# ScalarE's table loads wait for the first index tile of a recommendation tower

**Profile.** One profiled execution on the slowest core, in us unless ns is written; L12 is line 12 of the kernel. 1 busy time (PEld: TensorE's weight loads), 2 busy tenths in 40 slices (PEclk: granted clock), 3 DMA queues, 4 the chain that ended last, 5 costly groups with the idle time before them and its releaser, 6 DMA issues.

```text
span 391.1 us, 8841 instructions
## 1 busy us (share of the span) xinstructions
PE 356.2 (91%) x3125; PEld 349.0 (89%) x3125; DVE 194.5 (50%) x519; ACT 162.2 (41%) x300; POOL 274.9 (70%) x279
## 2 busy tenths in 40 slices
PE   0555989999899999999999999999999999999987
PEld 0555979999799989999899989999899989999987
DVE  1488626774247640775247640775247640772213
ACT  2354474355323735245423725255423725235512
POOL 4787777777777777777777777777777777777000
PEclk9989799999999999999999999999999999999999
DMA  7999242642253322522253322632253222514030
GB/s 190 244 256 274 61 113 59 149 100 57 67 124 98 100 61 70 150 84 71 63 122 100 99 62 71 154 81 69 61 124 84 53 63 71 142 49 84 15 72 3
DMA packets 46283, 38.85 MB, mean 99 GB/s; under 512 B 32766, under 2 KB 39158, under 8 KB 46266
## 3 DMA queue, kind: packets, MB, share of 16 engines
q1 hardware_dynamic: 35390, 18.42, 19.3%
q0 software_dynamic: 8704, 17.84, 18.0%
q10 hardware_dynamic: 2172, 2.37, 2.4%
HBM read 33.06 MB, written 5.55 MB: 99 GB/s over the span
## 4 chain that ended last, share of the span: by engine, by line
POOL 60%; issue 19%; PE 7%; SPq 6%; DMA 6%; ACT 1%; POOLq 0%; ACTq 0%; DVE 0%
POOL rows L408 60%; SPq L292 5%; DMA hot_ids<-ids 3%; PE gram L743 2%; PE lookup L708 2%; DMA pair_products<-stage 1%; DMA rows<-tbl,idx 1%; DMA inter<-pair_products 1%; PE lookup L724 1%; PE mlp L767 0%; PE mlp L768 0%; PE mlp L769 0%; SPq L335 0%; PE lookup L767 0%; PE lookup L857 0%
## 5 line engine op out<-in xcount | busy, mean ns | idle before, releaser
L408 POOL DMA_INDIRECT rows<-tbl,idx x272 | 274.2, 1008 | 86.2 <-issue 82.3
L708 PE MATMUL lookup<-hot,table_high 125*128 125x256 f32 x576 | 147.7, 295 | 17.8 <-DVE table_low L582 13.7
L577 DVE TENSOR_SCALAR hot<-hot_rows 128x512 fp32r<-128x512 f16 (+1 forms) x320 | 109.8, 409 | 107.3 <-PE lookup L708 98.2
L708 PE MATMUL lookup<-hot,table_low 125*128 125x256 f32 x576 | 144.3, 289 | 0.0
L708 PEld LDWEIGHTS lookup<-hot,table_high 125*128 125x128 f32 x576 | 114.1, 198 | 19.5 <-issue 13.6
L708 PEld LDWEIGHTS lookup<-hot,table_low 125*128 125x128 f32 x576 | 114.1, 198 | 0.0
L743 PE MATMUL gram<-emb 128*104 128x104 f32 x1024 | 96.6, 255 | 1.1 <-ACT emb L280 0.6
L743 PEld LDWEIGHTS gram<-emb 128*104 128x104 f32 x1024 | 95.4, 172 | 1.6 <-issue 1.6
L472 ACT COPY stage<-gram 104x416 f32<-104x416 f32 x128 | 64.8, 506 | 31.8 <-PE gram L743 31.6
L280 ACT COPY emb<-lookup 128x512 f32<-128x512 f32 (+1 forms) x40 | 21.8, 544 | 104.6 <-PE lookup L708 101.3
L724 PE MATMUL lookup<-ident,rows 128*128 128x128 f32 x272 | 40.1, 277 | 12.7 <-ACT emb L283 9.3
(11 more groups left out here) (81 smaller groups left out, 277.3 us busy)
## 6 DMA issues: line engine op xcount, KB each, us to landing
pair_products<-stage SPq DMA_DIRECT2D x28, 169.0 KB
rows<-tbl,idx POOLq DMA_INDIRECT x272, 2.6
raw<-tbl SPq DMA_DIRECT2D x5, 448.0 KB
hot_ids<-ids SPq DMA_DIRECT2D x8, 256.0 KB, 3.4
raw<-tbl ACTq DMA_DIRECT2D x4, 448.0 KB
inter<-pair_products SPq DMA_DIRECT2D x15, 117.0 KB
hot_ids<-ids SPq DMA_DIRECT2D x8, 192.0 KB, 3.3
hot_ids<-ids SPq DMA_DIRECT2D x8, 128.0 KB, 3.3
```

Of the source, the lines that this page charges most:

```text
L408: nc.gpsimd.indirect_dma_start(rows[h][:, n * EMBED:(n + 1) * EMBED], None, tables[f], bass.IndirectOffsetOnAxis(idx[:, tile, f:f + 1], ax ...
L577: nc.vector.tensor_scalar(hot[:, k, 0:n, :], hot_rows[:, first:first + n, :], float(k), None, ALU.is_equal).then_inc(hot_made, 1)
L708: last = nc.tensor.matmul(lookup[fill % LOOKUP_BANKS][:, n * SLAB:(n + 1) * SLAB], part[t][:, k * EMBED:(k + 1) * EMBED], hot[0:ROW_PARTS, ...
```

**Starting point.**

| what | value |
|---|---|
| median of 3 runs | 391.86 us (390.75 to 392.21) |
| profiled execution: time, span | 392.91 us, 391.1 us |
| TensorE matmul busy | 356.2 us (91%) |
| GpSimd busy | 274.9 us (70%) |
| VectorE, ScalarE busy | 194.5 us (50%), 162.2 us (41%) |
| chain that ended last | GpSimd gathers 60%, issue 19%, TensorE 7%, SyncE's queue 6%, DMA 6% |

**Reference program.**

```python
e = jnp.stack([tbl_0[ids[:, 0]], ..., tbl_25[ids[:, 25]]], axis=1)
combined = jnp.concatenate([dense_features[:, None, :], e], axis=1)
interactions = jnp.einsum('bfd,bgd->bfg', combined, combined)
iu, ju = jnp.triu_indices(27, k=1)
z = jnp.concatenate([dense_features, interactions[:, iu, ju]], axis=1)
h = jnp.concatenate([z, dense_features], axis=1)          # 607 wide
h = jnp.maximum(h @ W_top1 + b_top1, 0.0)                 # 512
h = jnp.maximum(h @ W_top2 + b_top2, 0.0)                 # 256
y = h @ W_top3
```

**Change tried.** ScalarE's instruction stream begins with the loads of the odd tables. A wait for the semaphore of the first index tile now stands ahead of them; the loads themselves, their order and SyncE's stream stay as they are.

```diff
 ...
+            act.wait_ge(idx_loaded, 16)
             for t in range(1, ONE_HOT, 2):
                 load_table(act, t)
             act.wait_ge(minus_first_row_made, 1)
```

**Outcome.** Change in run time: -0.46%.

The kernel after takes 390.07 us (median of 15 runs, 388.55 to 391.83); the kernel before, timed beside it, takes 391.86 us. The ratio is 0.9954, interval 0.9934 to 0.9973: 1.79 us or 0.46% less. The profiled executions are 392.91 us before and 389.67 us after, with spans of 391.1 and 387.9 us: 3.2 us apart, more than the medians. Ratios and their intervals are of fast runs alone: one execution, of the kernel with one table issued ahead of the wait, took 592.84 us at a granted clock of 0.565 and is left out of them.

A forecast was written before the change was run, and what follows sets the result against it. The prediction took GpSimd's serial row gathers to bound the kernel, with their start setting the end. Gathers starting 1.2 us earlier gave 391.9 - 1.2 = 390.7 us, the later tables' slip coming out of slack; range 389.2 to 392.2 us.

The forecast's parts named there:

- What bounds the kernel: GpSimd's 272 serial row gathers, about 0.95 us and 0.30 us of issue each; the end follows their start nearly one for one.
- How much sooner the index lands: The 13 KB index load, behind which ScalarE's tables move, lands in 2.4 us instead of 3.6; gathers start about 1.2 us earlier.
- ScalarE's own delay: ScalarE issues tables until about 8.5 us, about 1.8 us past its first activation's start, but waits for tables until 11.27 us anyway.
- The slack towards TensorE: The 35th gather has some 6.4 us of slack after TensorE's transpose; later tables take perhaps 1 us of it.
- The strongest way to the other side: Later tables delay TensorE's first slab by more than the slack, say 9 us; the 35th gather waits: about 394.5 us.

**Why the prediction was right, with one term too small.**

**The main cause.** The kernel's end follows the start of GpSimd's first gather, because 272 gathers run one behind the other and, in the traces, wait for nothing but the first index tile. The change lets that tile land 1.7 us after its issue instead of 3.6, the first gather starts at 3.33 us instead of 5.20, and the time falls from 391.86 to 390.07 us: 1.87 us in the trace, 1.79 us in the medians. It is shown by putting the start back: with the table loads left late and the first gather held to 5.38 us by a fill on GpSimd, the kernel took 392.06 us, ratio 1.0004 to the kernel before. With three fills it started at 9.38 us and took 396.66 us. The traces of all seven kernels bear it out: between two gathers there is never more than 0.32 us, and the span ends 30.0 to 30.5 us after the start of the last one, so what follows the gathers took the same in each.

| first gather at, us | kernel | median, us | ratio to before |
|---|---|---|---|
| 3.33 | after the change | 390.07 | 0.9954 |
| 3.40 | tables held until 11.15 us | 391.21 | 0.9988 |
| 4.81 | one table ahead of the wait | 392.06 | 0.9997 |
| 5.20 | before | 391.86 | 1 |
| 5.38 | one fill ahead of the gathers | 392.06 | 1.0004 |
| 7.13 | index load on ScalarE's queue | 393.29 | 1.0043 |
| 9.38 | three fills | 396.66 | 1.0116 |

**What bounds the kernel: right.** The prediction had the end follow the gathers' start nearly one for one. From 3.33 to 9.38 us the start moves by 6.05 us and the time by 6.59. In between the medians lie within 0.6 us of this line, save one: the kernel with the tables held until 11.15 us lies 1.1 us above it, for a reason that stays open.

**How much sooner the index lands: mis-sized.** The prediction estimated 2.4 us to the landing and so 1.2 us of gain, 390.7 us in all. This is the one term of its sum that was off. The load took 1.7 us, close to the 1.4 us of the quiet 8 KB store at the end, and the gain was half as large again. The competition with ScalarE's tables was nearly all of the excess. One table of 500 KB issued beside the index load is enough to bring it to 3.2 us and the kernel back to 392.06.

**ScalarE's own delay: mis-sized on the same account.** The prediction had ScalarE issuing until about 8.5 us, 1.8 us past its first activation. That did not fit its own landing: 0.74 + 2.4 + 3.98 gives 7.1 us. As the index landed earlier still, ScalarE was done at 6.57 us and the activation started on time. Nor did it then stand until 11.27 us for its first table: the copy of that table, which SyncE loads, began at 8.59 us. The next table, the first of ScalarE's, did land later, as predicted: its queue had moved 0.51 MB by 5 us before and nothing after. Yet its copy began at 10.59 us, as it no longer stood behind a late copy of the first.

**The slack towards TensorE: the step had a gap.** The 35th gather needs a transpose of TensorE's, and the prediction set 6.4 us of slack there against about 1 us of slip from the later tables. It left out that gathers which start earlier come earlier to the buffer they wait for. The 35th gather came 3.67 us sooner (49.27 instead of 52.94), the transpose before it 2.24 us later (48.41 instead of 46.17), and 0.56 us was left. It was enough, in this trace. Nor did the 2.24 us come from a late start of TensorE's first slab, as expected: its first matmul started sooner than before (12.95 us instead of 13.68). ScalarE waited for the second slab's indices until 40.13 us instead of 37.30, because SyncE issued that transfer at 28.41 us instead of 25.42; the transfer itself took 11.70 and 11.86 us.

**The strongest way to the other side did not happen, and late tables alone do not bring it.** It was to be a slip of TensorE's first slab by some 9 us, for which the 35th gather would wait. With ScalarE's tables held until 11.15 us TensorE's first matmul came 8.2 us later than after the change, but the transpose in question only 0.6 us later, since ScalarE waits until 40.1 us for the second slab's indices either way. Why SyncE came to issue them 3 us later than in the kernel before is not settled: with the index load on ScalarE's queue and its tables issued from 1.2 us, nearly as early as before, they landed at 40.20 us too, and with the tables as late as after the change and three fills ahead of the gathers at 38.21 us.

**What the pair of profiles would have told.** The profiled executions lie 3.24 us apart and invite the story that the gathers also became shorter. Held to the old start, the kernel had the shortest gathers of all in its trace (271.2 us in sum, 274.2 before) and, in the median, the time of before.

**What to carry to other kernels.**

When one engine's serial chain runs from a first small load to the end, every microsecond of that load's landing is a microsecond of the kernel, and bulk loads on another queue can double it; holding them back until it has landed is worth trying, if the work that they feed has slack. Check that slack from both sides: the chain that starts sooner also arrives sooner at its next wait. And judge a gain of half a per cent by medians with intervals: single traces of this kernel differ by more.

**What the runs showed of the hardware.**

A 13 KB load, the first on its queue, landed after 1.7 us with the other queue still quiet, after 3.2 us with one 500 KB table issued beside it on the other queue, after 3.6 us with four, and after 5.5 us when it led ScalarE's queue with SyncE's index broadcast and tables beside it. SyncE's own later transfers, issued from 1.20 us on behind it, did not keep it from landing in 1.7 us. It was the first on its queue each time, so its place there did not decide its landing; what the other queue was moving did.

Its packets show how. DMA packets of the kernel before, from 1.7 to 2.2 us and from 2.2 to 3.3 us; q10 is the queue of ScalarE's tables:

```profile
DMA packets 46, 0.01 MB, mean 26 GB/s; under 512 B 44, under 2 KB 44, under 8 KB 46
...
DMA packets 160, 0.27 MB, mean 243 GB/s; under 512 B 97, under 2 KB 97, under 8 KB 160
q10 hardware_dynamic: 63, 0.26, 64.9%
```

Of the kernel after, from 1.7 to 2.2 us:

```profile
DMA packets 144, 0.01 MB, mean 27 GB/s; under 512 B 144, under 2 KB 144, under 8 KB 144
```

The 144 small packets are the index tile's 128 rows and 16 of 4 bytes. After the change all of them started by 2.2 us, and the load landed at 2.44 us (0.74 + 1.7). Before, 44 had started by then and 97 more by 3.3 us, among 63 packets of the tables, and the load landed at 4.34 us (0.74 + 3.6). So about 1.1 of the 1.9 us, an estimate from the edges of these windows, is the load's own packets standing among the tables' packets. The other 0.8 us lies between the last of these packets and the landing.

The Trainium skill, "DMA: Bandwidth & Descriptors", section "Queues, rings and completion order", says that each DMA engine goes round the queues it has work for and takes a whole packet from one before it switches, and that a semaphore increment lands only after every earlier write of that engine, across its queues. The trace agrees with the first (97 small packets among 63 of the tables); whether the second makes the other 0.8 us, no run here separates.
